# Attention projections in frame parts, tiles gathered by the copies, sums folded on GpSimd, and filler products in four gaps

### Which function is being tuned?

```python
h = tokenizer(x)                                  # (64, 12, 192)
def attention(x):                                 # x is the layer norm of h
    q, k, v = (proj(W, b) for ...)                # 12 heads of 16
    scores = einsum('bhqd,bhkd->bhqk', q, k) / sqrt(16)
    attn = softmax(scores + mask)                 # 12 frames: one segment, each clip sees itself
    ctx = einsum('bhqk,bhkd->bhqd', attn, v)
    return ctx @ Wo.T + bo
h = h + attention(layernorm(h))
def ffn(x):
    gates = two best of softmax(x @ router_w), made to sum to 1
    routed = sum over experts of gate * ((silu(x @ w_gate) * (x @ w_up)) @ w_down)
    shared = (silu(x @ ws_gate) * (x @ ws_up)) @ ws_down
    alpha = sigmoid(x @ sg_w + sg_b)
    return alpha * shared + (1 - alpha) * routed
h = h + ffn(layernorm(h))
```

### What was edited?

Tokens are put in another order, from the loads of x on: a column of `yT_a` is now (parity of the clip, frame, eight clips, tile), so that one batch of frames is a run of columns of all tiles. q and k are multiplied in three parts of 128 columns: frames 0 to 3 of the first four tiles (EARLY), frames 4 and 5 of all tiles (LATE), and frames 0 to 3 of the last four tiles, which is left for between the steps. The copies put each part's columns into the tiles. The EARLY part starts once batch 0 is copied; the 15 filler products there go. In six of the eight tiles GpSimd adds the exponentials in two folds, from 48 to 12 a head, and VectorE sums the 12 one step later. The values are copied in four pieces rather than two. Filler stands in steps 5, 6 and 7. The last down products of the first three token tiles wait only for the first half of the gates' multiply, and the last additions take two tiles at once.

```diff
-QKV_FIRST = 6
-QKV_REST = (3, 3, 2, 2)
-REST = [("q", 0, 1, 4), ("q", 1, 1, 5), ("q", 2, 1, 6), ("v", 0, 0, 7), ("v", 1, 0, 4), ("k", 0, 1, 5),
-        ("k", 1, 1, 7), ("k", 2, 1, 6), ("v", 0, 1, 7), ("v", 1, 1, 4)]
+EARLY, LATE = 0, 2
+QKV = ([("qk"[k // 3], k % 3, EARLY, (4, 7)[k % 2]) for k in range(6)]
+       + [("qk"[k // 3], k % 3, LATE, (5, 6, 4, 7, 5, 6)[k]) for k in range(6)])
+QKV_EARLY, QKV_FIRST = 6, 12
+QKV_REST = (2, 3, 3, 2)
+QKV += [("v", 0, 0, 7), ("v", 1, 0, 4), ("v", 0, 1, 5), ("v", 1, 1, 6), ("q", 0, 1, 7),
+        ("q", 1, 1, 6), ("q", 2, 1, 7), ("k", 0, 1, 6), ("k", 1, 1, 6), ("k", 2, 1, 7)]
+CLOCK_AT = {5: 3, 6: 2, 7: 2}
+FOLDED = 6
...
+        def of_part(cols, t):
+            if t == LATE:
+                return cols.rearrange("p (g k) -> p g k", k=HALF)[:, :, HALF - P:]
+            v = cols.rearrange("p (g k a) -> p g k a", k=KT, a=NT)
+            return v[:, :, 0:P // PAIRS_T, NT // 2 * t:NT // 2 * (t + 1)]
...
             turn_tokens1(1)
-            keep_clock(15, 7)
-            turn_tokens1(2)
...
+            pe.wait_ge(yTa_ready, 1)
+            pe.wait_ge(yTb_ready, 1)
+            for g in range(3):
+                wait(pe, early_copied, g - 1)
+                qkv(g)
+            turn_tokens1(2)
+            for g in range(3, QKV_EARLY):
+                pe.wait_ge(early_copied, g - 1)
+                qkv(g)
             pe.wait_ge(yTa_ready, len(BATCHES))
             pe.wait_ge(yTb_ready, len(BATCHES))
-            for g in range(QKV_FIRST):
+            for g in range(QKV_EARLY, QKV_FIRST):
...
                 qkv(g)
...
+                if step_a == NT - 1:
+                    pe.wait_ge(h2_ready, OUT_STEP[NT - 2] + 1)
+                    keep_clock(3, 6)
+                if step_a in OUT_STEP:
+                    output(OUT_STEP[step_a])
+                if 0 <= step_a - 2 < NT:
                     values(step_a - 2)
+                if step_a in CLOCK_AT:
+                    keep_clock(CLOCK_AT[step_a], 4)
...
                 for f in range(NF):
+                    if d == len(DOWN) - 1 and f in (0, NF // 2):
+                        pe.wait_ge(gated, 2 * sum(len(experts(j)) for j in range(chunks[0])) + (1 if f == 0 else 2) * len(experts(chunks[0])))
...
+            def copy_values(a):
+                act.wait_ge(values_done, a + 1)
+                for c, rows in enumerate((P, WIDE)):
+                    made = av[0:rows, c, TT * a:TT * a + TT].rearrange("p (q par h f) -> p h par f q", q=PAIRS_T, par=2, h=2)
+                    read = ps[0:rows, 7, TT * c:TT * c + TT].rearrange("p (par f h q) -> p h par f q", par=2, h=2, q=PAIRS_T)
+                    for h in range(2):
+                        last = nc.scalar.activation(made[:, h], read[:, h], ACT.Copy)
+                last.then_inc(values_copied, 1)
             for step_a in range(NT + 2):
...
                 if step_a < len(QKV_REST):
-                    exponential(step_a)
                     first = sum(QKV_REST[:step_a])
                     for k in range(first, first + QKV_REST[step_a]):
...
                         copy_group(QKV_FIRST + k, rest_copied)
+                    if step_a >= 2:
+                        copy_turned(step_a - 2)
+                    exponential(step_a)
...
+                if a < FOLDED:
+                    pool.wait_ge(exp_done, a + 1)
+                    half, quarter = fold(a, 0), fold(a, 1)
+                    pool.tensor_tensor(half, att_own[:, a % 4, :, 0:KT // 2], att_own[:, a % 4, :, KT // 2:KT],
+                                       ALU.add).then_inc(halved, 1)
+                    pool.wait_ge(halved, a + 1)
+                    pool.tensor_tensor(quarter, half[:, :, 0:KT // 4], half[:, :, KT // 4:KT // 2], ALU.add).then_inc(quartered, 1)
                 pool.wait_ge(rsum_done, a + 1)
                 pool.tensor_tensor(att_own[:, a % 4], att_own[:, a % 4],
                                    rsum[:, :].unsqueeze(2).to_broadcast([TT, HEADS, KT]), ALU.mult).then_inc(scaled, 1)
...
+                if 0 <= step_a - 1 < FOLDED:
+                    dve.wait_ge(quartered, step_a)
+                    sum_tile(step_a - 1, fold(step_a - 1, 1))
...
-                    else:
-                        dve.wait_ge(acc_done, f + 1)
-                        nc.vector.tensor_tensor(acc[:, f, :], part, acc[:, f, :], ALU.add).then_inc(acc_done, 1)
+                    elif f % 2:
+                        dve.wait_ge(acc_done, NF)
+                        two = acc[:, f - 1:f + 1, :]
+                        nc.vector.tensor_tensor(two, ps[:, 4 + f // 2, 0:2 * E].rearrange("p (f e) -> p f e", e=E), two,
+                                                ALU.add).then_inc(acc_done, 1)
```

### What does the profiler show before the change?

How to read it: one execution, slowest core, us unless ns; L and a number is a source line. 1 busy time by engine, 2 the same in 40 slices (tenths; PEclk the granted TensorE clock), 3 DMA queues, 4 the chain that set the end, 5 groups by cost and what they waited for, 6 DMA issues and landing times.

```text
span 527.0 us, 11975 instructions
## 1 busy us (share of the span) xinstructions
PE 509.4 (97%) x4251; PEld 491.7 (93%) x4251; DVE 316.1 (60%) x725; ACT 273.8 (52%) x440; POOL 277.8 (53%) x352
## 2 busy tenths in 40 slices
PE   8999999999999999999999999889999899999997
PEld 7899999999999999999999999779898799999996
DVE  4577777777777777777784455856256765122222
ACT  1566767676767676767674457653245552012111
POOL 3565858585858585858533379755412400145434
PEclk7999999999999999999999999999999899999999
DMA  6400000000000000000007100001500000600001
GB/s 157 118 2 1 1 2 0 0 0 0 0 0 0 0 0 0 0 0 0 0 2 299 61 2 2 0 2 39 187 2 4 1 2 3 240 1 0 1 0 46
DMA packets 6496, 15.47 MB, mean 29 GB/s; under 512 B 1424, under 2 KB 5311, under 8 KB 5696
## 3 DMA queue, kind: packets, MB, share of 16 engines
q1 hardware_dynamic: 6464, 15.03, 8.4%
HBM read 13.82 MB, written 1.20 MB: 29 GB/s over the span
## 4 chain that ended last, share of the span: by engine, by line
PE 80%; ACT 6%; DVE 5%; issue 5%; POOL 2%; SPq 1%; DMA 0%; POOLq 0%; DVEq 0%; ACTq 0%
PE ps L676 26%; PE ps L1014 6%; PE ps L727 6%; PE ps L684 4%; PE ps L686 4%; PE ps L685 4%; PE ps L658 4%; ACT early L1078 3%; PE ps L620 2%; PE ps L993 2%; PE ps L994 2%; PE ps L997 2%; PE ps L995 2%; PE ps L996 2%; PE ps L650 2%
## 5 line engine op out<-in xcount | busy, mean ns | idle before, releaser
L1062 ACT ACTIVATE sq<-ps 128x512 f32<-128x512 f32 (+3 forms) x107 | 60.1, 562 | 114.9 <-PE ps L686 81.6
L1245 POOL TENSOR_TENSOR rstd<-vare,neg_half 128x4 f32<-128x4 f32 (+3 forms) x107 | 104.6, 978 | 9.7 <-POOL vare L1242 2.6
L676 PE MATMUL ps<-shared,x 128*128 128x128 f32 (+1 forms) x696 | 104.5, 298 | 0.4 <-ACT x L1069 0.4
L676 PEld LDWEIGHTS ps<-shared,x 128*128 128x128 f32 x696 | 93.6, 191 | 4.0 <-ACT x L1069 0.6
L676 PE MATMUL ps<-shared,early 128*128 128x128 f32 x672 | 89.5, 275 | 0.9 <-ACT early L1069 0.7
L1242 POOL TENSOR_TENSOR vare<-var,eps 128x4 f32<-128x4 f32 (+3 forms) x107 | 27.4, 256 | 116.3 <-DVE var L1391 116.3
L1391 DVE TENSOR_REDUCE var<-sq 128x4 f32<-128x512 f32 (+3 forms) x107 | 67.7, 633 | 34.4 <-ACT sq L1062 34.1
L676 PEld LDWEIGHTS ps<-shared,early 128*128 128x128 f32 x672 | 82.9, 192 | 1.5 <-ACT early L1069 0.9
L1237 POOL TENSOR_TENSOR rstd<-vare,neg_half 128x10 f32<-128x10 f32 x40 | 78.1, 1954 | 6.7 <-DVE vare L1364 5.4
L1398 DVE TENSOR_TENSOR yn<-ps,rstd 128x512 f32<-128x512 f32 (+3 forms) x107 | 68.2, 638 | 9.3 <-POOL rstd L1245 9.1
L1069 ACT ACTIVATE x<-ps,col 128x512 f32<-128x512 f32 (+3 forms) x96 | 71.3, 743 | 4.1 <-PE ps L727 4.1
(11 more groups left out here) (217 smaller groups left out, 961.0 us busy)
## 6 DMA issues: line engine op xcount, KB each, us to landing
x<-gate_table SPq DMA_DIRECT2D x1, 3072.0 KB, 11.3
shared<-in_down SPq DMA_DIRECT2D x1, 1728.0 KB, 7.8
wg_a<-in_gate SPq DMA_DIRECT2D x1, 1152.0 KB, 5.0
wg_b<-in_gate SPq DMA_DIRECT2D x1, 1152.0 KB, 7.4
wu_a<-in_up SPq DMA_DIRECT2D x1, 1152.0 KB, 9.7
wu_b<-in_up SPq DMA_DIRECT2D x1, 1152.0 KB, 12.0
shared<-in_x SPq DMA_DIRECT2D x2, 450.0 KB, 7.0
shared<-in_conv_w SPq DMA_DIRECT2D x1, 640.0 KB, 8.6
```

Source lines behind the costliest of these rows:

```text
L676: return nc.tensor.matmul(prod[g.bank][:, P * t:P * (t + wide)], src[:, P * frame:P * frame + P], cw[:, base + block:base + block + wide, ...
L1245: pool.tensor_tensor(rstd[:, g.par, 0:t], vare[:, g.par, 0:t], neg_half[:, 0:t], ALU.pow).then_inc(rstd_done, 1)
```

### How long did it take before?

| What | Value |
|---|---|
| median of 3 runs | 529.93 us |
| the profiled execution's own time | 528.83 us |
| span of the profiled execution | 527.0 us |
| TensorE busy | 509.4 us, 97% |
| VectorE busy | 316.1 us, 60% |
| GpSimd busy | 277.8 us, 53% |
| ScalarE busy | 273.8 us, 52% |
| TensorE's share of the chain that ended last | 80% |

### What did the forecast say?

The prediction took TensorE, busy for 97% of the span, to bound the kernel. Its terms, -0.8 - 1.5 + 1.0 - 0.8 - 0.4, were summed to -2.5 us; it forecast 527.2 us, range 523.8 to 530.0.

### Faster or slower?

Change in run time: -0.27%.

The changed kernel takes 528.07 us (median of 12 runs, 527.03 to 528.81), the kernel before 529.88 us (12 runs beside it, 527.50 to 530.33). The medians are 1.8 us apart; the ratio over all runs is 0.9973, with a 95% interval of 0.9961 to 0.9986, which is 1.4 us faster (0.7 to 2.1).

A forecast was written before the change was run, and what follows sets the result against it.

The forecast's parts named there:

- q and k started early: Ahead of attention: q and k's first third starts when batch 0 is copied, so first scores come 0.8 us sooner.
- Four steps shorter: First four attention steps, 19.0 us: they hold 2.7 us less TensorE work, of which 1.5 us is counted as gained.
- Later steps slower: Later attention steps: GpSimd's two extra adds and ScalarE's four value copies make them 1 us slower in all.
- Clock: Between 410 and 425 us: filler keeps the granted clock, 0.89 on average before; at most 1.6 us, 0.8 counted.
- Last products: At the end: products wait 0.29 us for GpSimd; halves and joined adds give 0.4 us.
- The rival of the prediction: Eight attention steps: GpSimd's adds, sum and multiply lengthen each by 0.7 us, +5.6 us, about 532 us; chance of slower 0.11.

### Why was the prediction near, and where its terms were wrong?

The main cause of the 1.8 us between the medians is not the largest part of the change, the new order of q and k, but the filler (products whose results nothing reads, put at four places between the products of attention) and the new last products. The kernel before with nothing but these two took 528.01 us, the whole change 528.07 us, while the frame parts, folds and copies alone took 528.40 us at a ratio of 1.0001 to the kernel before. In the profiled executions the filler put into the kernel before keeps the granted clock at 1.00 between 412 and 420 us, where it was 0.76 and 0.81 without, and the end comes 1.18 us sooner, counted from the first transposes of normed tokens as in all that follows; the last products give about 0.6 us more. The gain of the clock is had only in runs in which it would have fallen, 23 of 40; between runs of the two kernels without a fall the medians differ by 0.5 us.

The prediction was 527.2 us, with a range up to 530.0 that held the measured 528.07 us; its terms add up to -2.5 us, which is 527.4 us. That it came near is in part luck. It expected -1.3 us from frame parts and folds together, which in the traces gave -0.40 us and in the runs nothing clear of noise, and -1.2 us from filler and last products, which in the traces gave 160.20 - 158.36 = 1.84 us. Its five terms, in the order of the sum:

- **q and k started early, -0.8 us.** Right in kind, half the size: the first scores came 0.41 us sooner. The start came 2.5 us after the first transposes, about as foreseen, but the twelve groups took 3.00 + 8.04 = 11.0 us instead of 10.5 us. The price of a part had been scaled down by its columns, and groups of 128 columns came out at 0.92 us rather than 0.87.
- **Four steps shorter, -1.5 us.** This is the step that failed: they took 18.74 us instead of 19.00, a gain of 0.26. The prediction counted TensorE's work and not the order in it. With q and k ahead of a step's transposes, nothing stood between the transposes and the products with the values, and TensorE waited 0.74 us for ScalarE's copy in each of two steps. With the old order put back the steps took 17.71 us, a gain of 1.29, and the kernel 527.05 us. The size of the work was too favourable as well: the products of q and k in these steps went from 8.26 to 6.03 us, 2.2 us less and not 2.7, and those of v took 0.6 us more (below).
- **Later steps slower, +1.0 us.** From the scores of tile 4 to the transposes of the second norm the traces show +0.21 us, but this holds two things that cancel, the steps themselves and the clock. With filler in both kernels and no fall of the clock in either, the steps went from 14.64 to 15.46 us, 0.82 slower. With the folds taken out of the changed kernel they took 14.74 us. The folds do it only together with the filler: with folds and no filler the stretch from the scores of tile 4 to those of tile 7 took 9.23 us, with filler and no folds 9.61 us, with both 10.24 us. The four copies of values, which the prediction blamed as well, were not tried by themselves.
- **Clock, -0.8 us.** The mechanism was right. The size depends on the run: 1.18 us in the trace of the kernel before with filler alone, against an execution with the fall, about 0.6 us of it in the later steps and 0.65 from the transposes of the second norm to the hidden products; 0.53 us in the median, because the clock fell in some runs only. In the changed kernel the filler is worth nothing: without it the kernel took 527.82 us. There the filler of step 5 delays the next scores by 0.87 us, which no wait hides any more.
- **Last products, -0.4 us.** Measured -0.55 us in the whole change, and 0.66 us where they were added to the filler in the kernel before. The prediction had the wait of 0.29 us for GpSimd; the two sets of products together became 0.57 us shorter (4.06 us instead of 4.63) once they ran without a break.

The rival of the prediction, a GpSimd chain that adds 0.7 us to every one of eight steps, did not come about: with the filler in place the folds cost 0.7 us in all.

One loss had no term at all. In the new order of tokens the products of v load a tile's columns from every eighth column, 32 bytes apart, as weights; before, they were neighbours. Weight loads for v in the kernel before, by form (line, engine, operation, shapes, count, busy us, mean ns, idle before):

```profile
L881 PEld LDWEIGHTS ps<-wv_b,yT_m 65*48 65x48 f32 x64 | 3.4, 122 | 0.0
L881 PEld LDWEIGHTS ps<-wv_a,early 128*48 128x48 f32 x64 | 3.3, 122 | 0.2
```

and in the kernel after:

```profile
L910 PEld LDWEIGHTS ps<-wv_b,yT_m 65*48 65x48 f32 x64 | 4.5, 180 | 0.0
L910 PEld LDWEIGHTS ps<-wv_a,early 128*48 128x48 f32 x64 | 4.5, 180 | 0.1
```

The same loads went from 122 to 180 ns, and a pair of v groups on the chain from 2.81 to 3.13 us: 0.6 us over both pairs. The Trainium skill, page "SBUF — State Buffer", section "Door 1: The DMA port swizzle", says that an access that leaves its 16-byte line pays a penalty. This trace agrees for weights read 32 bytes apart, beside 122 ns for neighbouring columns of the same shape; that the distance is the cause is argued, since no run puts back the columns of v by themselves.

### What carries over to other kernels?

When work is taken out of a stage, ask what it stood in front of: products that filled the wait for a copy cannot be moved ahead of what the copy waits for without paying for the wait. Filler is free only where a longer wait follows it anyway; in the same step it cost nothing in the kernel before and 0.87 us in the rearranged one. Where the clock falls in some runs only, a difference of medians holds the number of falls too: three sets of runs of the same kernel before had medians of 529.88, 529.35 and 528.86 us. When a change has several parts, build each half by itself before the gain is credited to the larger one.

### What was not expected of the hardware?

The first 16 us differ between executions although TensorE's program is the same there. Rows of the timeline of the kernel before, setup products (L767, L636):

```profile
5.84 1.05 PE L767 MATMUL ps<-gram,shift_sb 60*105 60x60 f32 x8 [0.40 <-DVE gram L1463]
...
8.15 1.03 PE L636 MATMUL ps<-gband,stageT 105*128 105x200 f32 x2 [0.16 <-DVE stageT L1348]
```

and of the kernel after:

```profile
6.06 1.78 PE L799 MATMUL ps<-gram,shift_sb 60*105 60x60 f32 x8
...
9.29 1.04 PE L668 MATMUL ps<-gband,stageT 105*128 105x200 f32 x2
```

Granted clock between 8 and 10 us, before (length, busy time and instructions by engine, granted clock, DMA share, GB/s):

```profile
8.00:10.00 2.00, 1.66 (x5) 1.39 (x6) 0.97 (x4) 0.00 (x0) 0.00 (x0) 0.50 0.96 234
```

and after:

```profile
8.00:10.00 2.00, 2.00 (x7) 1.65 (x8) 0.80 (x3) 0.00 (x0) 0.00 (x0) 1.00 0.69 182
```

The records give 0.50, the 1.2 GHz level, in one and 1.00, the 2.4 GHz level, in the other, yet the same products take 1.03 and 1.04 us. Within the kernel after, filler at a recorded 1.00 goes from 2.77 / 12 = 0.23 us for each of its records to 1.05 / 8 = 0.13 us (the granted clock is 1.00 in the rows of both stretches):

```profile
12.67 2.77 PE L652 MATMUL ps<-id_f 128*128 128x128 f32 x12
...
17.21 1.05 PE L652 MATMUL ps<-id_f 128*128 128x128 f32 x8
```

The execution with the record of 1.00 throughout is the one that comes out of the start 1.2 us later. Both kinds occur in both kernels: of the changed kernel's twelve runs, the five with a mean clock of 0.993 to 0.994 took 527.03 to 527.31 us, the seven with 1.00 took 527.96 to 528.81 us. So a row of 1.00 from the very start is not proof of full speed; what the products take is. The Trainium skill, page "TensorE: Matmul & The Clock Gate", section "Seeing it yourself", warns that clock events in traces have been seen to be unreliable, and this case bears it out. Why one execution starts faster than another was not tried.
